# Half of the exponentials head by head on six PSUM banks, sliced first loads, tile stores, and one block for middle and experts

**Trace summary.** The page is one execution under the profiler, slowest core; times in us unless marked ns, Lnnn a source line. Parts: engine busy times, 40 slices in busy tenths (PEclk is TensorE's granted clock), DMA queues, the critical chain, the costliest instruction groups (busy, mean ns, idle before and its releaser), DMA issues. The chain is left out here.

```text
span 2913.7 us, 36671 instructions
## 1 busy us (share of the span) xinstructions
PE 2856.8 (98%) x14229; PEld 1752.3 (60%) x14229; DVE 2153.7 (74%) x1586; ACT 1697.8 (58%) x2128; POOL 90.0 (3%) x43
## 2 busy tenths in 40 slices
PE   7999999999899999999999999999999999999998
PEld 4888888888644444344444443445554588888887
DVE  5544444444498989898989898957466798888887
ACT  3112111211398989898989898925351377777775
POOL 0000000000000000000000000000000320000000
PEclk9999999999999999999999999999999999999999
DMA  5555555555555555555555555520103399999995
GB/s 207 181 186 188 192 182 187 188 193 182 171 131 128 128 124 125 127 132 124 128 122 131 128 128 125 124 71 24 64 13 129 143 391 345 346 346 349 347 348 201
DMA packets 228186, 515.46 MB, mean 177 GB/s; under 512 B 17986, under 2 KB 83906, under 8 KB 198460
## 3 DMA queue, kind: packets, MB, share of 16 engines
q1 hardware_dynamic: 224460, 505.15, 55.1%
q0 software_dynamic: 3584, 8.39, 1.2%
HBM read 400.03 MB, written 113.44 MB: 176 GB/s over the span
## 5 line engine op out<-in xcount | busy, mean ns | idle before, releaser
L832 DVE TENSOR_TENSOR AC<-AC,PR 128x2048 f32<-128x2048 f32 x440 | 969.6, 2281 | 0.0
L796 ACT ACTIVATE PR<-PS 128x1024 f32<-128x1024 f32 x866 | 831.7, 1034 | 78.9 <-PE PS L721 78.8
L721 PE MATMUL PS<-QS,KS 128*128 128x512 f32 x2048 | 607.9, 422 | 22.2 <-PEq L500 8.8
L721 PEld LDWEIGHTS PS<-QS,KS 128*128 128x128 f32 x2048 | 345.4, 188 | 388.3 <-ACT PR L796 260.1
L734 PE MATMUL PS<-PR,VC 128*32 128x512 f32 x4096 | 492.5, 598 | 1.1 <-ACT PR L796 1.1
L883 DVE TENSOR_TENSOR WL<-RAW,WH 128x2048 fp32r<-128x2048 f32 x192 | 436.2, 2286 | 60.8 <-ACT WH L878 60.8
L370 ACT ACTIVATE KH<-PS,bk_s 128x512 fp32r<-128x512 f32 x128 | 88.0, 688 | 561.0 <-PE PS L421 561.0
L878 ACT ACTIVATE WH<-RAW 128x2048 fp32r<-128x2048 f32 x192 | 361.8, 1913 | 1.3 <-PEq L933 1.1
L277 DVE SCALAR_TENSOR_TENSOR KL<-PS,bk_s,KH 128x512 fp32r<-128x512 f32 x128 | 95.7, 750 | 268.7 <-ACT KH L370 268.7
L734 PEld LDWEIGHTS PS<-PR,VC 128*32 128x32 f32 x4096 | 106.9, 109 | 247.0 <-issue 245.6
L421 PE MATMUL PS<-CH,WKH 128*128 128x512 f32 x512 | 203.2, 397 | 12.5 <-DVE CL L272 12.5
(11 more groups left out here) (200 smaller groups left out, 3298.3 us busy)
## 6 DMA issues: line engine op xcount, KB each, us to landing
KS<-kh_d SPq DMA_DIRECT2D x256, 256.0 KB
RAW<-in_gw SPq DMA_DIRECT2D x64, 1024.0 KB, 5.6
RAW<-in_up_w SPq DMA_DIRECT2D x64, 1024.0 KB, 5.1
RAW<-in_down_w SPq DMA_DIRECT2D x64, 1024.0 KB, 5.1
AT<-in_ctx SPq DMA_DIRECT2D x32, 1024.0 KB, 5.7
kh_d<-KH SPq DMA_DIRECT2D x32, 1024.0 KB, 4.4
kl_d<-KL SPq DMA_DIRECT2D x32, 1024.0 KB, 6.5
v_d<-VS SPq DMA_DIRECT2D x128, 256.0 KB, 3.0
```

What stands on the lines that cost most here:

```text
L721: mm = pe.matmul(PS[:, take(*BANK[m]), :], KS[N % 2][:, j, t * P:(t + 1) * P], QS[bg % 2][:, j, :], start=True, stop=True)
L796: nc.scalar.activation(PR[tile % BUFS][:, 2 * hp:2 * hp + 2], PS[:, first:first + 2, :], ACT.Exp, scale=SCALE).then_inc(s_exp, 1)
L832: v.tensor_tensor(a[i % 2][:], a[i % 2][:], p[:], ALU.add).then_inc(s_acc, 1)
```

**Old kernel.**

- median of three runs: 2913.43 us
- profiled execution: 2915.47 us, span 2913.7 us
- mean granted TensorE clock: 0.997
- TensorE / VectorE / ScalarE busy: 98% / 74% / 58%
- 782 to 1905 us (attention): TensorE, VectorE, ScalarE busy: 1108.2, 1033.3, 981.3 of 1123 us
- 60 to 800 us: TensorE busy: 729.7 of 740 us
- 2260 to 2880 us (experts): TensorE, VectorE, ScalarE busy, DMA share: 618.1, 542.7, 418.5 of 620 us, 0.89

**Computes.**

```python
x = x + xattn(layernorm(x), ctx, ctx, mask, Wq, bq, Wk, bk, Wv, bv, Wo, bo)  # x (2, 512, 512), ctx (2, 8192, 512)
x = x + attn(layernorm(x), W_qkv, b_qkv, W_lat, b_lat, W_proj, b_proj)       # window of 7 keys
x = x + ffn(layernorm(x), ...)                                             # 16 experts, 128 tokens each

# xattn: 16 heads of 32
att = einsum('bhqd,bhkd->bhqk', q, k) / sqrt(32)
att = where(mask == 0, -inf, att)
out = einsum('bhqk,bhkd->bhqd', softmax(att), v) @ Wo.T + bo
...
# ffn, for each expert e with its 128 best tokens xin:
up = einsum('ecd,efd->ecf', xin, up_w) + up_b[:, None, :]
g = einsum('ecd,efd->ecf', xin, gw) + gb[:, None, :]
eo = einsum('ecf,edf->ecd', silu(g) * up, down_w) + down_b[:, None, :]
# + shared: silu(x @ sh_gate.T) * (x @ sh_up.T) @ sh_down.T
```

**Modification.** In the attention, the ring has 6 banks, the denominators a fixed bank, and the values another. Of every four exponentials of a pair of tiles the first and the last are split in two, one per head; each score signals by itself. The buffers for exponentials go from 10 to 6, and the tiles that TensorE sums are spread over the group (11, 23, 35, 47, 59), each summed when it is there. The first weights, context chunk and queries are loaded, split and multiplied in slices. The last chunk's values are stored tile by tile. In the middle one values product moves ahead of the first scores, and the experts' code, otherwise as it was, moves from a block of its own into functions called at the end of the middle's block; the first expert's rows are turned ahead of the last `down`.

```diff
@@ -106,6 +105,8 @@
 
             v = nc.vector
             for i in range(TT):
+                if i % 2 == 0:
+                    chain.engine.wait_ge(s_x[i // 2], 16)
                 n = chain.mark(v.bn_stats(tmp[:, i, 0:6], src[:, i, :]))
             chain.engine.wait_ge(chain.sem, n)
             for i in range(TT):
@@ -215,9 +217,11 @@
                     for g in range(G):
                         sp.dma_start(v_d[g, n], VS[s][:, :, g * P:(g + 1) * P]).then_inc(s_kvst[s], 16)
 
-                sp.dma_start(WK[:].bitcast(F32), wk).then_inc(s_wk, 16)
-                sp.dma_start(CX[0], ctx_t[0]).then_inc(s_cx[0], 16)
-                sp.dma_start(X[:], x.rearrange("(i p) d -> p i d", p=P)).then_inc(s_x, 16)
+                for c in range(DC):
+                    sp.dma_start(WK[:, c].bitcast(F32), wk[:, c]).then_inc(s_wk[c], 16)
+                    sp.dma_start(CX[0][:, c], ctx_t[0][:, c]).then_inc(s_c0[c], 16)
+                for i in range(TT // 2):
+                    sp.dma_start(X[:, 2 * i:2 * i + 2], x[2 * i * P:(2 * i + 2) * P].rearrange("(i p) d -> p i d", p=P)).then_inc(s_x[i], 16)
                 sp.dma_start(ident[:], ident_d).then_inc(s_small, 16)
                 sp.dma_start(blocks[:], blocks_d).then_inc(s_small, 16)
                 sp.dma_start(bq_s[:], bq).then_inc(s_small, 16)
@@ -260,7 +264,15 @@
...
-                stores(NC_ALL - 1, 1)
+                n, s = NC_ALL - 1, 1
+                sp.wait_ge(s_kh, n * G + G)
+                sp.dma_start(kh_d[:, n].rearrange("g p k -> p g k"), KH[s][:].bitcast(F32)).then_inc(s_kvst[s], 16)
+                sp.wait_ge(s_kl, n * G + 2 * G)
+                sp.dma_start(kl_d[:, n].rearrange("g p k -> p g k"), KL[s][:].bitcast(F32)).then_inc(s_kvst[s], 16)
+                for t in range(KT):
+                    sp.wait_ge(s_vs, n * KT + KT + t + 1)
+                    sp.dma_start(v_d[:, n, :, t, :].rearrange("g p d -> p g d"),
+                                 VS[s][:, t, :].rearrange("p (g d) -> p g d", g=G)).then_inc(s_kvst[s], 16)
...
@@ -295,10 +307,20 @@
...
-                dve.wait_ge(s_whi, 1)
-                v.tensor_tensor(WKL[:], WK[:].bitcast(F32), WKH[:].bitcast(F32), ALU.subtract).then_inc(s_wlo, 1)
-                split(0, 0)
-                dve.wait_ge(s_x, 16)
+                for c in range(DC):
+                    last = c == DC - 1
+                    if last:
+                        dve.wait_ge(s_whi, 1)
+                    else:
+                        dve.wait_ge(s_fhi, 2 * c + 1)
+                    v.tensor_tensor(WKL[:, c], WK[:, c].bitcast(F32), WKH[:, c].bitcast(F32), ALU.subtract
+                                    ).then_inc(s_wlo if last else s_flo, 1)
+                    if last:
+                        dve.wait_ge(s_chi, 1)
+                    else:
+                        dve.wait_ge(s_fhi, 2 * c + 2)
+                    v.tensor_tensor(CL[0][:, c], CX[0][:, c], CH[0][:, c].bitcast(F32), ALU.subtract
+                                    ).then_inc(s_clo if last else s_flo, 1)
                 emit_layernorm(chain, X, XN, tmp, s_xn, 1)
...
@@ -370,9 +392,12 @@
...
-                act.wait_ge(s_wk, 16)
-                nc.scalar.activation(WKH[:], WK[:].bitcast(F32), ACT.Copy).then_inc(s_whi, 1)
-                split(0, 0, 0)
+                for c in range(DC):
+                    last = c == DC - 1
+                    act.wait_ge(s_wk[c], 16)
+                    nc.scalar.activation(WKH[:, c], WK[:, c].bitcast(F32), ACT.Copy).then_inc(s_whi if last else s_fhi, 1)
+                    act.wait_ge(s_c0[c], 16)
+                    nc.scalar.activation(CH[0][:, c], CX[0][:, c], ACT.Copy).then_inc(s_chi if last else s_fhi, 1)
...
@@ -437,8 +462,18 @@
...
-                pe.wait_ge(s_wlo, 1)
-                keys(0, 0)
+                for c in range(DC):
+                    if c < DC - 1:
+                        pe.wait_ge(s_flo, 2 * c + 2)
+                    else:
+                        pe.wait_ge(s_wlo, 1)
+                        pe.wait_ge(s_clo, 3)
+                    for g in range(G):
+                        for k, (w, a) in enumerate(((WKH, CH), (WKH, CL), (WKL, CH))):
+                            mm = pe.matmul(PS[:, g, :], w[:, c, g * P:(g + 1) * P], a[0][:, c, :],
+                                           start=(c == 0 and k == 0), stop=(c == DC - 1 and k == 2))
+                        if c == DC - 1:
+                            mm.then_inc(s_kps, 1)
...
@@ -632,36 +667,32 @@
         s_s, s_exp, s_pv, s_acc, s_l, s_o, s_rec, s_norm = (sem(n) for n in (
             "scores_ready", "exp_ready", "tile_values_added", "sums_added",
             "denominator_ready", "output_copied", "reciprocal_ready", "output_normal"))
-        UN = 2 * KT
         GT = NCH * KT
         NM, BATCH = BG * GT * J, 2 * J
         KVB, QSB = 4 * 16, 4 * 16
-        LEAD, OUTB = 7, 7
-        RING, BUFS, KEPT = 7, 10, list(range(GT - 5, GT))
+        LEAD, RING, OUTB, SUMB = 7, 6, 7, 6
+        BUFS, KEPT = 6, [11, 23, 35, 47, 59]
         ADDED = [q for q in range(GT) if q not in KEPT]
         MARKS = len(ADDED) - 2
 
-        def bank_tables():
-
-            ring = deque((k, None, 0) for k in range(RING))
-            banks, sums = [], []
-            for m in range(NM):
-                g, v = divmod(m, J * GT)
-                if g and v == LEAD + BATCH:
-                    sums.append(ring.popleft())
-                if g and v == LEAD + BATCH + 2 * (RING - 1):
-                    ring.appendleft((sums[-1][0], "reciprocal", g))
-                banks.append(ring.popleft())
-                ring.append((banks[-1][0], "exp", m // 2 + 1))
-            sums.append((4, None, 0))
-            return banks, sums
-
-        BANK, SUMS = bank_tables()
+        def halved(u):
+
+            return u % 4 in (0, 3)
+
+        def exponentials(m):
+
+            return m + 1 if halved(m // 2) else m // 2 * 2 + 2
 
         def added(tile):
 
             g, q = divmod(tile, GT)
             return g * MARKS + max(1 + (ADDED.index(q) >= 2), ADDED.index(q) - 1)
+
+        PARTS = len(KEPT) + 1
+
+        def summed(bg, q):
+
+            return PARTS * bg + 1 + KEPT.index(q)
 
         with attn, ExitStack() as s5, nc.Block() as block:
             def sb(name, shape, dt=F32):
@@ -684,10 +715,10 @@
...
-                            sp.wait_ge(s_s, (bg - 1) * 2 * GT)
+                            sp.wait_ge(s_s, (bg - 1) * J * GT)
                         load_queries(sp, bg % 2, bg)
                     if N >= 2:
-                        sp.wait_ge(s_s, (N - 1) * UN)
+                        sp.wait_ge(s_s, (N - 1) * J * KT)
...
@@ -718,10 +741,10 @@
...
-                    mm = pe.matmul(PS[:, take(*BANK[m]), :], KS[N % 2][:, j, t * P:(t + 1) * P], QS[bg % 2][:, j, :],
-                                   start=True, stop=True)
-                    if m % 2:
-                        mm.then_inc(s_s, 1)
+                    if m >= RING:
+                        pe.wait_ge(s_exp, exponentials(m - RING))
+                    pe.matmul(PS[:, m % RING, :], KS[N % 2][:, j, t * P:(t + 1) * P], QS[bg % 2][:, j, :],
+                              start=True, stop=True).then_inc(s_s, 1)
...
@@ -735,20 +758,23 @@
...
-                def column_sums(bank, src, start=False, stop=False):
+                def column_sums(src, start=False, stop=False):
 
                     for j in range(J):
-                        m = pe.matmul(PS[j * DH:(j + 1) * DH, bank, :], ones[:], src[:, j, :], start=start, stop=stop)
+                        m = pe.matmul(PS[j * DH:(j + 1) * DH, SUMB, :], ones[:], src[:, j, :], start=start, stop=stop)
                     return m
 
+                def kept_sums(bg, q):
+
+                    if q == KEPT[0] and bg:
+                        pe.wait_ge(s_rec, bg)
+                    column_sums(PR[(bg * GT + q) % BUFS], start=q == KEPT[0]).then_inc(s_l, 1)
+
                 def denominator(bg):
 
-                    bank = take(*SUMS[bg])
-                    for q in KEPT:
-                        column_sums(bank, PR[(bg * GT + q) % BUFS], start=q == KEPT[0])
                     pe.wait_ge(s_acc, (bg + 1) * MARKS)
-                    column_sums(bank, AC[bg % 2][0])
-                    column_sums(bank, AC[bg % 2][1], stop=True).then_inc(s_l, 1)
+                    column_sums(AC[bg % 2][0])
+                    column_sums(AC[bg % 2][1], stop=True).then_inc(s_l, 1)
...
@@ -756,10 +782,12 @@
                     bg, q = divmod(2 * p, GT)
                     for m in range(p * BATCH + LEAD, min((p + 1) * BATCH + LEAD, NM)):
                         score(m)
-                    pe.wait_ge(s_exp, 4 * p + 4)
+                    pe.wait_ge(s_exp, 8 * p + 8)
                     values(2 * p)
                     values(2 * p + 1)
-                    if bg and q == 0:
+                    if q + 1 in KEPT:
+                        kept_sums(bg, q + 1)
```

(227 more changed lines are left out.)

181 lines of the change are left out of this document (10 added, 171 removed).

**After the run.** Run time went down by 2.2%.

The changed kernel takes 2849.12 us (four runs, 2848.27 to 2854.03) beside 2913.26 us for the kernel before: ratio 0.9782, 95% interval 0.9769 to 0.9794, 64 us less.

What follows compares the result with a forecast made beforehand. The prediction took a closed loop of TensorE and ScalarE in attention as the bound; 46 + 8 + 6 + 2 + 3 + 1 = 66 us less gave 2847 us, between 2828 and 2872.

Steps and rivals of the forecast that it cites:

- a closed loop: In attention TensorE and ScalarE wait in turn, 4.13 us per pair of tiles; forecast 3.95 us, 256 times, 46 us less.
- A single exponential's price: In attention two single exponentials step by 0.47 us each against 0.94 us for a double, costing about 0.05 us more.
- the other reading: In attention singles cost 0.60 us each, ScalarE bounds at 4.3 us a pair, about 2940 us; chance of slower 0.03.
- the sum: Whole kernel: savings of 46 + 8 + 6 + 2 + 3 + 1 = 66 us, giving 2847 us.
- The group ends: In attention, spreading the denominator sums keeps their work but takes out some 8 us of waits at group ends.
- Start and stores: Sliced first loads start TensorE near 5 us, about 6 us gained; storing by tile before attention saves about 2 us.
- one block for middle and experts, and the reordered values products: Single block removes the 1.90 us gap and slow matmuls behind it, about 3 us; reordered values products give 1 us.
- VectorE would show through with six buffers: In attention VectorE's 1033 us busy is a floor under the new 1067 us; some delays may show, counted into the range.

**Why the prediction was right in its time, and where steps of it missed.**

**The main cause: a closed loop, not a full engine.** The prediction said that TensorE and ScalarE wait for each other in turn: values product, score, exponential, score, values product, once per pair of tiles, at 4.13 us. The change puts one score in place of two, and two single exponentials of a bank each in place of one of two banks, into that loop, and 3.95 us was forecast. The trace after shows 3.95 to 3.96 us, 256 times, about 45 us of the 64 us. That the loop is the cause is shown by changing it alone: on the same six banks, with every exponential taking two banks, the pitch was 4.87 us and the kernel took 3078.2 us (one run); with only one of the two that lie in the loop split, 4.45 us and 2969.8 us (one run); with the two outside the loop split as well, 3.95 us and 2849.7 us beside 2849.1 us. If ScalarE's throughput had set the time, fewer instructions would have helped, and they cost 229 us. After the change the loop is nearly at its end as a limit: eight scores take 2.17 us where, from the steps in the traces (0.49 us and seven times 0.23), an estimate without any wait is 2.10 us. So TensorE's own pace is about 3.9 us a pair, and a still shorter loop could gain only some 0.07 us of 3.95.

**Six banks alone would have been a loss.** The ring of six lets the values product hang one exponential later than the ring of seven did: with six banks and double exponentials the kernel was 165 us slower than before (3078.2 against 2913.3 us). What gains is six banks together with single exponentials at the two places of the loop. Single exponentials on a ring of seven were not run, so what the shorter ring adds or costs beside them is not shown.

**A single exponential's price.** The prediction went by the step between two singles, 0.47 us, not by their 0.60 us duration, and named the other reading as the way to a slower kernel. With the step the sum held. One number in it does not follow: it priced a double exponential at 0.94 us and two singles at 0.05 us more, but 2 x 0.47 is 0.94. The 0.94 us are a row of four, 3.77 us, divided by four; without the last one's full 1.03 us the step of a double is (3.77 - 1.03) / 3 = 0.91 us, so two singles cost 0.03 us more. In "ScalarE: Activation LUTs", section "What ACT_TABLE_LOAD costs", the Trainium skill states 186 ns plus 0.833 ns per element for immediate scale and bias, and about 93 ns of overlap back to back. The durations here agree (the page's figures give an estimate of 612 ns for 512 elements, 0.60 us in the trace; 1039 ns for 1024, 1034 ns as the mean in the kernel before); the overlap was larger, 0.60 - 0.47 = 0.13 us, and the measurement decides.

**The group ends: a step that failed in its cause, and was mis-sized.** The prediction put 8 us on waits around the denominator sums, to be removed by spreading them. Attention gave 56.8 us in all, 45 by the pitch, so about 12 us lie here. The list of TensorE's waits in the attention before has them, 12.3 us in all, of which the first row alone is 8.3 us:

```profile
PE PS L721 <- DVE RC L814: 8.3, 7, 1.2
PE PS L721 <- ACT PR L800: 2.2, 9, 0.3
PE PS L721 <- ACT PR L796: 1.8, 9, 0.3
```

(Columns: who waited for whom, us in total, times, the longest.) After the change none of them is left. And spreading is not what takes them out: with the sums in one piece again, but a bank of their own, a group took 133.3 us as against 133.4 with spread sums and 140.6 before, of which 32 x 0.18 = 5.8 us is the pitch. The bank borrowed from the ring had made the scores wait, up to 1.2 us a group for the reciprocal, and that wait is gone with the sums in one piece too. Whether the 4.0 us for ScalarE went by the bank or by the single exponentials, the runs do not separate.

**Start and stores.** Forecast 6 and 2 us. The first product, forecast near 5 us, went from 12.50 to 6.24 us, and stage one ended 6.4 us earlier; the first score came 2.7 us sooner after it. With these parts and the old attention the kernel took 2905.6 us beside 2914.3, ratio 0.9971, and its timeline shows 6.0 and 2.6 us.

**The step that failed: one block for middle and experts, and the reordered values products.** The prediction said that the single block removes the gap of 1.90 us and the slow matmuls behind it, about 3 us, and the reordering gives 1 us. From the second output projections to the first expert product it was 391.0 us before and 391.1 us after. The 1.90 us wait at the block's border was replaced by two waits on VectorE, 0.46 us before the last down product and 0.98 us before the first expert product, which waits until VectorE has added the last down product out of its PSUM bank. Together with the two waits in the windowed attention, 2.36 us before and 2.55 us after, that leaves nothing of the 4 us: 1.90 us went and 1.44 us came. (With the new attention but the old middle the stretch took 389.3 us; there eight matmuls that ran 1.7 us longer in the other kernels, in a part granted 0.91 of the clock, ran at the 2.4 GHz level, so the code had no part in it.) Timeline of TensorE with the new attention but two blocks as before:

```profile
2246.62 0.60 PE L1256 MATMUL PS<-ident,AT 128*128 128x128 f32 x4
2249.11 0.47 PE L1646 MATMUL PS<-BIAS,PICK 128*128 128x512 f32 x1 [1.90 <-PEq L927]
2249.42 0.40 PE L1657 MATMUL PS<-WH,XEH 128*128 128x512 f32 x1
2249.65 0.39 PE L1657 MATMUL PS<-WL,XEH 128*128 128x512 f32 x1
```

The gap is the same 1.90 us, and yet the products behind it follow 0.31 and then 0.23 us apart, where in the kernel before eight followed 0.43 us apart. So the gap by itself does not make them slow. Whether it has a part in it stays open, with two kernels that have it and one trace of each; in the six traces of kernels with a single block the first 10 us of the experts were all granted 1.00. Busy time in the first 10 us of the experts, engine by engine, with the granted clock third from the end, of the kernel before:

```profile
2307.70:2317.70 10.00, 10.00 (x37) 8.10 (x38) 6.63 (x4) 5.94 (x4) 8.03 (x6) 0.83 0.92 365
```

and of the one with two blocks and the new attention:

```profile
2249.11:2259.11 10.00, 10.00 (x46) 8.29 (x47) 7.38 (x4) 6.23 (x5) 8.30 (x5) 1.00 0.93 356
```

Part of the first stretch ran at the 1.2 GHz level, after the same idle time that left the clock at 2.4 GHz in the second. Of the start of a kernel, "TensorE: Matmul & The Clock Gate", section "What's actually happening", in the Trainium skill says that the number of matmuls at the lower clock differs between runs of the same kernel. No run here shows that, as these are two kernels and a place in their middle. The experts took 606.0 us before and 604.6 after, but 604.2 with two blocks and 606.1 with one block and the old attention, so the 1.4 us are not the block's either: before, they are the eight slow matmuls, 8 x 0.20 = 1.6 us, and in the kernel with one block and the old attention a second wait for VectorE of 1.24 us.

In the middle the reordering only moved the waits: 0.87 and 1.49 us ahead of the first windowed scores before, 1.33 and 1.22 us further on after.

**Why the sum still held.** Forecast 66 us, measured 64: 4 us too much for the blocks and the order, 4 us too little for the group ends. That these all but cancel is luck. The forecast's worry that VectorE would show through with six buffers did not come true: it was busy 1033 of 1069 us, and in the list of ScalarE's waits after the change only TensorE appears:

```profile
ACT PR L825 <- PE PS L746: 48.2, 46, 1.8
ACT AT L804 <- PE PS L757: 0.6, 4, 0.2
```

(Columns as above.)

**What to carry to other kernels.**

Where two engines both look nearly full and yet a steady pitch is longer than either one's work, write down the loop of waits with its durations: what counts is what stands between the release and the next release, and only instructions in it are worth shortening, even at the price of more of them, until an engine's own pace is reached. Here splitting an instruction in two paid where its first or last part was waited for; the same split outside the loop brought nothing (2849.7 against 2849.1 us). A bank lent out of the ring cost until its last reader was done, and the block border that was removed only showed the waits for VectorE that it had hidden.

**What was not expected of the hardware.**

The exponential of one PSUM bank lasts 0.60 us, but the next single one starts 0.47 us after it, where an estimate from the figures of the Trainium skill in "ScalarE: Activation LUTs", section "What ACT_TABLE_LOAD costs", is 0.52 us; in a run of fifteen with a semaphore wait between them it was 0.49 us. An idle time of TensorE of 1.90 us was followed once by eight matmuls at the 1.2 GHz level (0.43 us apart) and once by none.
